# A transformer block on one Trainium2 core: a new order of softmax, weight splits and opening, and low-rank products as row strips of 64

**Profile.** The page is one execution under the profiler, slowest core; times in us unless marked ns, Lnnn a source line. Parts: engine busy times, 40 slices in busy tenths (PEclk is TensorE's granted clock), DMA queues, the critical chain, the costliest instruction groups (busy, mean ns, idle before and its releaser), DMA issues.

```text
span 815.7 us, 15195 instructions
## 1 busy us (share of the span) xinstructions
PE 799.9 (98%) x6091; PEld 656.6 (80%) x6091; DVE 640.2 (78%) x646; ACT 331.4 (41%) x374; POOL 522.1 (64%) x453
## 2 busy tenths in 40 slices
PE   8999999999999999999999999999799999999998
PEld 6777888888888888888888888888688888888476
DVE  6789888888888888987889778889789888851442
ACT  4655555555555555572213135430411431322520
POOL 4998887333333333519989995969999999700430
PEclk9999999999999999999999999999899999999999
DMA  7031111111111112204444323274404714418502
GB/s 204 28 81 51 51 51 51 52 51 51 51 51 51 51 51 68 87 2 174 161 181 193 135 86 117 104 107 157 148 6 154 290 72 155 155 45 256 126 27 78
DMA packets 80735, 81.87 MB, mean 100 GB/s; under 512 B 26044, under 2 KB 61212, under 8 KB 78652
## 3 DMA queue, kind: packets, MB, share of 16 engines
q1 hardware_dynamic: 79904, 81.23, 30.5%
q10 hardware_dynamic: 796, 0.15, 0.1%
HBM read 64.97 MB, written 16.40 MB: 100 GB/s over the span
## 4 chain that ended last, share of the span: by engine, by line
PE 91%; DVE 5%; ACT 2%; POOL 1%; issue 1%; POOLq 0%; DVEq 0%
PE psum L859 13%; PE psum L861 12%; PE psum L860 12%; PE psum L805 7%; PE psum L807 7%; PE psum L806 7%; PE psum L1058 6%; PE psum L1075 3%; PE psum L1087 3%; PE psum L1077 3%; PE psum L1089 3%; PE psum L1076 3%; PE psum L1088 3%; PE psum L898 3%; PE psum L1146 2%
## 5 line engine op out<-in xcount | busy, mean ns | idle before, releaser
L498 POOL TENSOR_TENSOR w_raw<-w_raw 128x256 f32<-128x256 f32 x31 | 46.2, 1490 | 125.3 <-DMA w_raw<-in_wk 125.0
L859 PE MATMUL psum<-t_hi,w_hi 128*128 128x512 f32 x248 | 100.3, 404 | 0.2 <-DVE qk_sb L1621 0.2
L861 PE MATMUL psum<-t_hi,w_lo 128*128 128x512 f32 x248 | 96.8, 390 | 0.0
L860 PE MATMUL psum<-t_lo,w_hi 128*128 128x512 f32 x248 | 96.6, 390 | 0.0
L1359 ACT ACTIVATE sq<-qk_sb 128x1024 f32<-128x1024 f32 x31 | 32.9, 1062 | 143.3 <-issue 128.6
L1629 DVE TENSOR_TENSOR sumsq<-sumsq,sq 128x1024 f32<-128x1024 f32 x62 | 79.7, 1286 | 0.0
L859 PE MATMUL psum<-mix_hi,w_hi 128*128 128x512 f32 x186 | 72.8, 392 | 0.6 <-DVE w_lo L1544 0.6
L861 PE MATMUL psum<-mix_hi,w_lo 128*128 128x512 f32 x186 | 72.5, 390 | 0.0
L860 PE MATMUL psum<-mix_lo,w_hi 128*128 128x512 f32 x186 | 72.4, 389 | 0.0
L1398 ACT ACTIVATE at_hi<-psum,params 128x512 fp32r<-128x512 f32 x64 | 43.7, 687 | 60.8 <-PE psum L1058 60.8
L1058 PE MATMUL psum<-p_blocks,v_sb 128*128 128x128 f32 x512 | 61.3, 282 | 5.7 <-DVE at_lo L1818 5.7
(11 more groups left out here) (287 smaller groups left out, 2132.6 us busy)
## 6 DMA issues: line engine op xcount, KB each, us to landing
v_sb<-v_scr_dram SPq DMA_DIRECT2D x6, 2048.0 KB, 8.0
v_scr_dram<-v_sb SPq DMA_DIRECT2D x9, 1024.0 KB, 3.9
w_raw<-in_wq SPq DMA_DIRECT2D x32, 256.0 KB, 2.9
w_raw<-in_wk SPq DMA_DIRECT2D x32, 256.0 KB, 3.2
wv_raw<-in_wv SPq DMA_DIRECT2D x16, 512.0 KB, 4.4
toep<-kpad_dram SPq DMA_DIRECT2D x2, 4096.0 KB, 14.4
wo_raw_a<-in_wo SPq DMA_DIRECT2D x4, 1024.0 KB, 5.3
wo_raw_b<-in_wo SPq DMA_DIRECT2D x4, 1024.0 KB, 5.3
```

Source lines behind the costliest of these rows:

```text
L859: mm(bank(n), wh, hi[:, c, tok], start=(i == 0), stop=False)
L860: mm(bank(n), wh, lo[:, c, tok], start=False, stop=False)
L861: last = mm(bank(n), wl, hi[:, c, tok], start=False, stop=(i == 1))
```

**Timings so far.**

| what | value |
|---|---|
| time, median of 3 runs | 819.44 us (817.24 to 820.11) |
| the profiled execution's own time | 817.96 us |
| its span | 815.7 us |
| PE busy | 799.9 us (98% of the span) |
| DVE busy | 640.2 us (78%) |
| POOL busy | 522.1 us (64%) |
| ACT busy | 331.4 us (41%) |
| share of PE in the chain that ended last | 91% |

**Computes.**

```python
h = einsum('bct,bcd->bdt', x, cond_weights[cond])          # channel mix
q, k, v = rms(h @ Wq + bq) * gq, rms(h @ Wk + bk) * gk, h @ Wv + bv
attn = softmax(q k^T / sqrt(128))                           # 32 heads of 128
x = x + (attn v) @ Wo + bo
y = (causal convolution of x with K(log_dt, C, A) + x * D) * (position < length)
A_eff = einsum('bn,nri->bri', gate, lora_A);  B_eff = einsum('bn,nor->bor', gate, lora_B)
out = x + y @ kernel + bias + (y @ A_eff^T) @ B_eff^T + (y @ lora_A_shared^T) @ lora_B_shared^T
```

**Modification.** Four things are changed; what is computed stays the same.

1. Opening. The first head's weights are loaded before the second half of x, and ACT and DVE split them before all mix outputs and not in the middle of them. The three small loads move from ACT's queue to SP's. PE's opening spin uses a tile of ones that is set first. DVE makes the second head's first low part before `t_low`, and its second low part before the last `t_low`.
2. Attention, DVE and ACT. `soft_max(3)` moves from before unit 2's outputs to behind them, `soft_norm(3)`, `spread(3)` and `soft_max(4)` follow; the sums of unit 2 go into `acc` in the middle of unit 3's outputs. ACT's exponentials follow that order, so its splits of the output weights after units 1 and 3 no longer stand behind an exponential of two units ahead.
3. The low-rank up-products contract over 64 rows at the strip's own position, and the even and odd group of a pair alternate, each into its own bank. The output uses four banks. For pairs 1 to 3 they open the bank, ahead of the feed-forward products, for pair 0 they close it.
4. The zeroing of `ax_hi` and `ax_lo` is gone.

```diff
 O_BANK = (0, 1, 6, 7)
+OUT_BANK = (6, 7, 4, 5)
 GROUP_ORDER = (3, 0, 1, 2)
...
+            load_qk(0, 0)
             load_x(1)
             load_x(3)
-            load_qk(0, 0)
             load_qk(1, 1)
+            sp.dma_start(small[:, SM["log_dt"], :], every_partition(log_dt, 32)).then_inc(misc_in, 16)
+            sp.dma_start(len_row_i[:], bass.AP(lengths.tensor, 0, [[0, BPG], [1, BATCH], [1, 1]])).then_inc(misc_in, 16)
+            sp.wait_ge(d_zero, 1)
+            for q in range(4):
+                sp.dma_start(d_rows[32 * q + CA - 1:32 * q + CA, :],
+                             bass.AP(ssm_d.tensor, 8 * q, [[0, 1], [1, 8]])).then_inc(misc_in, 16)
...
+            gp.memset(ones[:], 1.0).then_inc(const_ok, 1)
             gp.memset(probe[:], 1.0).then_inc(probe_ok, 1)
...
             gp.memset(ident[:], 0.0).then_inc(const_ok, 1)
-            pool.wait_ge(const_ok, 1)
+            pool.wait_ge(const_ok, 2)
             gp.affine_select(out=ident[:], in_=ident[:], compare_op=ALU.not_equal, fill=1.0, base=0,
...
                                repeat(src, 1, 2)).then_inc(c_dup, 1)
-            gp.memset(ones[:], 1.0).then_inc(const_ok, 1)
             token_sums(0)
...
                 gp.tensor_tensor(acc[:, g, :], acc[:, g, :], fb_rows[:], ALU.add).then_inc(bias_ok, 1)
-            pool.wait_ge(conv_mm, 4)
-            for tile in (ax_hi, ax_lo):
-                gp.memset(tile[:].bitcast(F32), 0.0).then_inc(ax_zero, 1)
-
...
-            def product3(out, terms, close=True):
+            def product3(out, terms, close=True, fresh=True):
...
                 for n, (lh, ll, rh, rl) in enumerate(terms):
-                    mm(out, lh, rh, start=(n == 0), stop=False)
+                    mm(out, lh, rh, start=(fresh and n == 0), stop=False)
                     mm(out, lh, rl, start=False, stop=False)
...
-            pe.wait_ge(const_ok, 2)
-            spin(4, ident[:, :], 7)
+            pe.wait_ge(const_ok, 1)
+            spin(5, ones[:, :], 7)
             pe.wait_ge(cond_in, 48)
...
                    start=True, stop=True).then_inc(mixw_mm, 1)
-            spin(3, ident[:, :], 7)
+            spin(3, ones[:, :], 7)
...
-            pe.wait_ge(const_ok, 2)
+            pe.wait_ge(const_ok, 3)
             pe.wait_ge(prm_in, 16 * 9)
...
             pe.wait_ge(flo_ok, 1)
-            for g in range(G):
-                o = bank(6 + g % 2)
-                if g >= 2:
-                    pe.wait_ge(out_ok, g - 1)
+
+            def feed_forward(g, first):
+
+
                 batches = slice(BPG * g, BPG * g + BPG)
-                product3(o, [(y_hi[:, c, batches, :], y_lo[:, c, batches, :], ffn_hi[:, c, :], ffn_lo[:, c, :])
-                             for c in range(KC)], close=False)
-                if g < 2:
-                    pe.wait_ge(axlo_ok, g + 1)
-                if g == 0:
-                    pe.wait_ge(blo_ok, 1)
-                mm(o, ax_hi[:, g, :], b_hi[:, g // 2, :], start=False, stop=False)
-                mm(o, ax_hi[:, g, :], b_lo[:, g // 2, :], start=False, stop=False)
-                mm(o, ax_lo[:, g, :], b_hi[:, g // 2, :], start=False, stop=True).then_inc(out_mm, 1)
+                return product3(bank(OUT_BANK[g % 4]), [(y_hi[:, c, batches, :], y_lo[:, c, batches, :], ffn_hi[:, c, :], ffn_lo[:, c, :])
+                                                        for c in range(KC)], close=not first, fresh=first)
+
+            def low_rank_up(j, first):
+
+
+                for n, (left, right) in enumerate(((ax_hi, b_hi), (ax_hi, b_lo), (ax_lo, b_hi))):
+                    for k in range(2):
+                        rows = slice(2 * RANK * k, 2 * RANK * k + 2 * RANK)
+                        last = mm(bank(OUT_BANK[(2 * j + k) % 4]), left[rows, 2 * j + k, :], right[rows, j, :],
+                                  start=(first and n == 0), stop=(not first and n == 2), tile_position=(2 * RANK * k, 0))
+                        if not first and n == 2:
+                            last.then_inc(out_mm, 1)
+
+            feed_forward(0, True)
+            feed_forward(1, True)
+            pe.wait_ge(axlo_ok, 2)
+            pe.wait_ge(blo_ok, 1)
+            low_rank_up(0, False)
+            for j in range(1, G // 2):
+                if j >= 2:
+                    pe.wait_ge(out_ok, 2 * j - 2)
+                low_rank_up(j, True)
+                for k in range(2):
+                    feed_forward(2 * j + k, False).then_inc(out_mm, 1)
...
                     act.dma_start(prm_nat[:, n, NSTATE * k:NSTATE * k + NSTATE], v).then_inc(prm_in, 16)
-            act.dma_start(small[:, SM["log_dt"], :], every_partition(log_dt, 32)).then_inc(misc_in, 16)
-            act.dma_start(len_row_i[:], bass.AP(lengths.tensor, 0, [[0, BPG], [1, BATCH], [1, 1]])).then_inc(misc_in, 16)
-            act.wait_ge(d_zero, 1)
-            for q in range(4):
-                act.dma_start(d_rows[32 * q + CA - 1:32 * q + CA, :],
-                              bass.AP(ssm_d.tensor, 8 * q, [[0, 1], [1, 8]])).then_inc(misc_in, 16)
...
-            for n in range(4):
-                mix_out(n)
             act.wait_ge(w_in[0], 32)
...
                           w_raw[0][:, 0:4, :].rearrange("p b n -> p (b n)"), ACT.Copy).then_inc(whi0_ok, 1)
-            for n in range(4, G):
+            for n in range(G):
                 mix_out(n)
...
                 if i == 24:
-                    act.wait_ge(const_ok, 2)
+                    act.wait_ge(const_ok, 3)
                     act.wait_ge(wvlo_ok, 28)
...
                     split_o(n // 2, 1)
-                if n < 2:
+                if n < 4:
                     exp_scores(n + 1)
...
                     kern_out()
-                if 0 < n < 6:
-                    exp_scores(n + 2)
                 if n % 2 == 1 and n < 7:
                     split_o(n // 2 + 1, 0)
+                if 3 <= n < 6:
+                    exp_scores(n + 2)
...
             act.wait_ge(ax_mm, 1)
-            act.wait_ge(ax_zero, 2)
             for k in range(2):
...
-            for n in range(4):
-                mix_out(n)
             dve.wait_ge(whi0_ok, 1)
...
                             w_hi[0][:, 0:4, :].rearrange("p b n -> p (b n)").bitcast(F32), ALU.subtract).then_inc(wlo_ok, 1)
-            for n in range(4, G):
+            for n in range(G):
                 mix_out(n)
...
+            dve.wait_ge(whi1_ok, 1)
+            second_lo(0, 3).then_inc(wlo1_ok, 1)
             for n in range(3):
                 t_low(n)
-            dve.wait_ge(whi1_ok, 1)
-            second_lo(0, 3).then_inc(wlo1_ok, 1)
-            t_low(3)
             dve.wait_ge(whi_ok, 1)
             second_lo(3, 7).then_inc(wlo_ok, 1)
+            t_low(3)
             dve.wait_ge(gqk_ok, 1)
...
             spread(2)
-            soft_max(3)
             accumulate(1, (0, 1))
...
             accumulate(1, (2, 3))
-            for n in range(2, 8):
-                attn_out(n)
+            attn_out(2)
+            soft_max(3)
+            split_o(1, 1)
+            soft_norm(3)
+            spread(3)
+            soft_max(4)
+            for n in range(3, 8):
+                attn_out(n, range(QUAD))
+                if n == 3:
+                    accumulate(2, range(HG))
+                attn_out(n, range(QUAD, OCT))
                 if n % 2 == 0:
...
                     dve.wait_ge(out_dma[g % 2], 16 * (g // 2))
-                v.tensor_tensor(o_stage[:, g % 2, :], bank(6 + g % 2), acc[:, g, :], ALU.add).then_inc(out_ok, 1)
+                v.tensor_tensor(o_stage[:, g % 2, :], bank(OUT_BANK[g % 4]), acc[:, g, :], ALU.add).then_inc(out_ok, 1)
```

More of the change, by code:

```diff
@@ L271, in build_program @@
         mask_ok, x2p_ok, xt_mm = sem("mask_ok"), sem("x2p_ok"), sem("xt_mm")
-        conv_mm, y_ok, ax_zero, ax_mm, axhi_ok, axlo_ok, bhi_ok, blo_ok = (
-            sem(n) for n in ("conv_mm", "y_ok", "ax_zero", "ax_mm", "axhi_ok", "axlo_ok", "bhi_ok", "blo_ok"))
+        conv_mm, y_ok, ax_mm, axhi_ok, axlo_ok, bhi_ok, blo_ok = (
+            sem(n) for n in ("conv_mm", "y_ok", "ax_mm", "axhi_ok", "axlo_ok", "bhi_ok", "blo_ok"))
         bias_ok = sem("bias_ok")
```

**Outcome.**

| what | before | after |
|---|---|---|
| time, median | 818.74 us (817.24 to 820.11, 4 runs) | 806.06 us (805.45 to 807.98, 4 runs) |
| span of the profiled execution | 815.7 us | 803.7 us |
| PE busy | 799.9 us (98%) | 795.6 us (99%) |

A forecast was written before the change was run, and what follows sets the result against it. PE was taken to bound the kernel, busy for 98% of the span. Attention 7.5, opening 2.0 and tail 2.4 summed to 11.9 us, so 819.4 would become about 807.5 us, expected range 805 to 811.5 us.

The forecast's parts named there:

- Attention: Unit 2 of attention: removing PE's 5.71 us wait for at_lo and 2.74 us of slower clock frees 8.45 us, counted 7.5.
- two reasons for VectorE's late outputs: Unit 2: soft_max(3) stood ahead of DVE's outputs, and its weight split waited for ACT, which had unit 3's exponential first.
- the moved softmax would fit into the next units: Attention units 2 and 3: softmax work moves there, with DVE estimated to arrive within 1 us of PE's need.
- The opening: Opening: PE's waits of 1.4 us for mix_lo and 0.6 us for w_lo should nearly go, 2.0 us.
- the first wait: Opening: PE's 1.4 us wait for mix_lo should nearly go once the first weight split leaves the middle of the mix outputs.
- The tail: Low-rank up-products at the end, 5.4 us for eight groups: overlapping row strips would save half, 2.7 us, counted 2.4.
- The way to a slower time that I gave: Attention: DVE some 6 us late for several units, clock lost, strips not overlapping; about 826 us; slower by over 0.3%: 0.03.

**Why the prediction was right.**

I predicted 807.5 us (805 to 811.5); 806.06 us were measured, from 818.74 us. The main cause is one wait of PE (TensorE) in the third of eight attention units, unit 2, and the lowered clock behind it: 8.3 of the 12.0 us by which the profiled span shrank lie between the starts of that unit and of the next. Of the rest, 2.7 us were gained before it, 1.4 us in the tail (the low-rank and feed-forward products at the end), and 0.4 us were lost in between.

- Attention, forecast as a loss of 8.45 us of which I counted 7.5 us: right. With only the old order of softmax, weight splits and exponentials put back, PE waited 5.06 us again and the next four heads took 6.45 us in place of 3.73 us; the kernel took 813.5 us. With only the new order on the old kernel it took 809.7 us, with 817.3 us for the old kernel in the same job. I had named two reasons for VectorE's late outputs, the softmax of the next unit in front of them and ScalarE's exponential ahead of its weight split, for which VectorE waits. Both hold: with ScalarE's new order alone the wait is 3.63 us, so the exponential's share is 1.4 us of wait, and the softmax in front is the rest.
- That the moved softmax would fit into the next units, with VectorE arriving within 1 us of the need: right, but with only 0.2 us to spare. With the four sums of unit 2 placed ahead of unit 3's outputs, 2.5 us of work, PE waited 2.29 us and lost another 1.73 us of clock; the kernel took 809.9 us.
- The opening, forecast as 2.0 us from two waits of 1.4 and 0.6 us: right that both go and that together they are worth about 2 us. By the start of unit 2 the gain was 2.7 us in the first profile and 2.0 to 2.8 us over all profiles with the new opening; the part above 2.0 us I had not forecast, and its cause stays open. With the old order of the opening put back the span was 2.2 us longer and the kernel took 807.6 us. What the sum hides is that the first wait was worth nothing by itself. With the first head's weights still split early, but the second head's low part made behind VectorE's `t_low` work (another set of low parts), as in the old kernel, PE waited 1.57 us for it and the first scores started at 38.6 us, as in the old kernel. The early split is worth something only because the next wait is moved as well; the other way round was not run.
- The tail, counted as 2.4 us and up to 2.7 us: this term was mis-sized; it measured 1.4 us. Its mechanism, that products in two row strips run at the same time, is right: with all up-products (the second of the two low-rank products) in one strip the tail took 2.8 us longer. What the step left out is the change between full rows and strips: each change stretches the two distances around it from 0.23 us to 0.32 to 0.34 us, and with the three blocks of strips merged into one the tail is 0.83 us shorter, about 0.4 us for each block that went. Three blocks eat 1.3 of the 2.7 us. The Trainium skill says on its page "TensorEngine Tiling (Array Packing)", section Key Properties, that a change of tiling mode drains the engine; the trace agrees, with about 0.2 us a change.
- The way to a slower time that I gave, vector work late for several units, did not come: every other unit took what it took before to within 0.5 us.

The mechanisms held, but that the sum came so near is in part luck: attention and the opening gave 0.8 and 0.7 us more than counted, the tail gave 1.0 us less, and 0.4 us were lost that no term had.

**What to carry to other kernels.**

A wait of a saturated TensorE can cost more than its length, as those of 2.3 to 5.7 us did here: read how long the same work takes behind the wait, and add that. Where an engine executes its list in order, ask of each item in front of an urgent one whether it is needed that early, and test the slack that is left by putting one item back. Small contractions can share TensorE as row strips, but batch them: every change between full rows and strips has its price, and with six to twelve products a block half of the gain was lost to it here.

**What the runs showed of the hardware that was not expected.**

- Two row strips advance independently of the order in the program: with the three products of one strip written ahead of the three of the other, they still ran in pairs, 0.23 us for two, so the fourth as written began beside the first. The Trainium skill states on its page "TensorE: Matmul & The Clock Gate", section The mechanism, that matmuls start in strict program order; here the measurement decides against it, since in that order, with one product at a time in a strip, the twelve products of the first block would have needed nine slots of 0.23 us, 2.0 us, and from the first of them to the product behind them 1.6 us passed (780.97 to 782.56 us).
- The clock falls behind shorter waits than I had thought: after one of 2.29 us (granted clock 0.69 in the next 5.5 us), and, ahead of the low-rank down-product (the first of the two low-rank products), after three of 0.43, 0.54 and 0.69 us close together (0.54 in the next 3.6 us, 1.67 us lost). With 0.19, 0.54 and 0.69 us in the same place it stayed at 1.00. The new kernel stands near that edge there: of its two profiles one shows the fall (the down-product took 5.38 us) and one does not (3.71 us), so this is one source of its scatter from run to run.
